# Head matmuls of 512 columns over high and low features, with the second attention's target logits taken through HBM

### What is the reference?

```python
x: [128, 64, 512]   adj: [64, 64]   W_heads: [4, 512, 512]   W_out: [2048, 512]
def _gat_heads(x, adj, W, a):
    O = W.shape[-1]
    Wh = jnp.einsum('bnf,hfo->bhno', x, W)
    f1 = jnp.einsum('bhno,ho->bhn', Wh, a[:, :O])
    f2 = jnp.einsum('bhno,ho->bhn', Wh, a[:, O:])
    e = f1[:, :, :, None] + f2[:, :, None, :]
    e = jnp.where(e > 0, e, LEAKY_ALPHA * e)
    e = jnp.where(adj[None, None] > 0, e, NEG_INF)
    attn = jax.nn.softmax(e, axis=-1)
    return jnp.einsum('bhnm,bhmo->bhno', attn, Wh)
h = jax.nn.elu(_gat_heads(enc_inputs, adj, W_heads, a_heads))
h = jnp.transpose(h, (0, 2, 1, 3)).reshape(B, N, -1)
out = _gat_heads(h, adj, W_out[None], a_out[None])[:, 0]
out = jax.nn.elu(out)
ffn = jnp.maximum(out @ w1 + b1, 0.0) @ w2 + b2
y = ffn + out
ln = (y - mu) / jnp.sqrt(var + LN_EPS) * ln_gamma + ln_beta
result = _layernorm(x + ln, axis=-1)
```

### Which lines change?

The high and the low features of a tile stand in one tensor `g_both`. `head` multiplies the high weights by both in one matmul of 512 columns, into both halves of the bank, and the low weights by the high features, 256 columns, into the first half. ScalarE copies the second half of the bank to SBUF, and VectorE adds the first half to it (`h_sum`, in memory of `attn[:, 1]`); the exponent and the last step of the ELU read the sum. TensorE's wait for the bank is for that sum and no longer for the ELU. ScalarE rounds a tile after the copy of the next one (`h_round`), and VectorE does its other work of a tile between the sum and the ELU (`between`). Inside the loop the target logits of the second attention, formerly a diagonal on GpSimd and a spread matmul, are stored to a small HBM tensor and loaded back, broadcast over the partitions; `scores2`, `exps2` and others come one tile later. The last chunk keeps the diagonal and the matmul.

```diff
@@ -117,8 +117,7 @@
...
             pass
-        g_hi = sb("g_hi", [P, NH, FT, T], F32R)
-        g_lo = sb("g_lo", [P, NH, FT, T], F32R)
+        g_both = sb("g_both", [P, 2, NH, FT, T], F32R)
         with nc.sbuf_tensor("f_buf", [P, CP, P], F32) as f_buf:
...
@@ -240,6 +241,9 @@
...
 
+        g_hi, g_lo = (g_both[:, k, :, :, :] for k in range(2))
+        h_sum = attn[:, 1, :, :, :].rearrange("p a h n -> p (a h n)").rearrange("p (k n) -> p k n", k=2)
+
         u_split = u_then_batch[:, 0:FT * 4 * NH].rearrange("p (f s k) -> p f s k", f=FT, s=2)
...
@@ -280,6 +284,7 @@
...
         has_second = lambda c: not isinstance(c, int) or c + 2 < CHUNKS
+        l_by_batch = l_mid.rearrange("a (b n) -> b a n", b=2)
         f_by_batch = f_mid.rearrange("(a b r) n -> b a r n", a=CP, b=2)
...
@@ -323,16 +328,28 @@
...
 
-            def f_from_memory(c):
+            def f2_from_memory(c):
                 sp.wait_ge(f_out, c * 16)
...
                                  f2_rows.partition_broadcast(N)).then_inc(f2_in, 16)
+
+            def f1_from_memory(c):
                 for b, rows in enumerate(both_halves):
...
                                      allow_slow_non_contiguous=True).then_inc(f1_in, 16)
+
+            def logits2_to_memory(c):
+                sp.wait_ge(logits2_done, c + 1)
+                sp.dma_start(l_mid.rearrange("a n -> n a"), logits2[:, 1, :], allow_slow_non_contiguous=True)\
+                    .then_inc(l_out, 16)
+
+            def logits2_from_memory(c):
+                sp.wait_ge(l_out, (c + 1) * 16)
+                for b, rows in enumerate(both_halves):
+                    sp.dma_start(attn2[rows, :, :], l_by_batch[b].partition_broadcast(N)).then_inc(l_in, 16)
 
...
@@ -346,7 +363,14 @@
...
                     f_to_memory(c + 1)
-                    f_from_memory(c + 1)
+                if not first:
+                    logits2_to_memory(c - 1)
+                if not last:
+                    f2_from_memory(c + 1)
+                if not first:
+                    logits2_from_memory(c - 1)
+                if not last:
+                    f1_from_memory(c + 1)
                     if has_second(c):
...
@@ -489,7 +513,7 @@
...
                 elif u == 1:
-                    after(pe, h_elu, c * TILES)
+                    after(pe, h_summed, c * TILES)
                 elif u == 2:
...
@@ -505,9 +529,9 @@
...
                 h, ot = v // OT, v % OT
-                to = h_ps[v % 2][:, 0:T]
+                both = h_ps[v % 2][:, :].rearrange("p (k n) -> p k n", k=2)
                 if 0 in parts:
-                    after(pe, h_elu, c * TILES + v - 1)
+                    after(pe, h_summed, c * TILES + v - 1)
                     if v == 1:
...
@@ -516,9 +540,11 @@
...
                     w_lo = wh_lo[:, h, ft, ot * P:(ot + 1) * P]
-                    mm(to, w_hi, g_hi[:, h, ft, :], start=ft == 0, stop=False)
-                    mm(to, w_hi, g_lo[:, h, ft, :], start=False, stop=False)
-                    last = mm(to, w_lo, g_hi[:, h, ft, :], start=False, stop=ft == FT - 1)
+                    if ft == 0:
+                        mm(both, w_hi, g_both[:, :, h, ft, :], start=True, stop=False)
+                    mm(both[:, 0, :], w_lo, g_hi[:, h, ft, :], start=False, stop=False)
+                    if ft:
+                        last = mm(both, w_hi, g_both[:, :, h, ft, :], start=False, stop=ft == FT - 1)
                 if FT - 1 in parts:
...
@@ -536,17 +562,15 @@
...
 
-            def spread2(c, in_loop):
-                pe.wait_ge(diag2_done, c + 1)
-                if in_loop:
-                    pe.wait_ge(g_lo_done, (c + 2) * GQ)
-                else:
-                    after(pe, o_elu, c * CP)
+            def spread2_last():
+                pe.wait_ge(diag2_done, 1)
+                pe.wait_ge(o_elu, LAST * CP)
                 mm(x_ps[1][:, 0:P], same_batch.bitcast(F32), attn2[:, :, :], start=True, stop=True)\
...
                 pe.wait_ge(attn2_done, c + 1)
+                after(pe, o_elu, c * CP)
                 for p in range(CP):
...
@@ -582,8 +606,6 @@
...
                     if not first:
-                        if v == 3:
-                            spread2(c - 1, True)
                         if v == 8:
...
@@ -771,23 +793,33 @@
...
 
+            def h_round(c, v):
+                act.wait_ge(h_elu, c * TILES + v + 1)
+                act.activation(h_hi[:, v % RING, :], h_full[:, v % RING, :], copy).then_inc(h_hi_done, 1)
+
             def iteration(c, par, first, last):
...
                 for v in range(TILES):
-                    act.wait_ge(h_ps_done, c * TILES + v + 1)
-                    after(act, t_done, c * TILES + v - LAG)
-                    act.activation(h_full[:, v % RING, :], h_ps[v % 2][:, 0:T], exp).then_inc(h_exp, 1)
+                    n = c * TILES + v
+                    if not first and not last and v == 2:
+                        f_cols_out(c + 1)
+                    act.wait_ge(h_ps_done, n + 1)
+                    after(act, h_elu, n - 1)
+                    act.activation(h_sum[:, v % 2, :], h_ps[v % 2][:, T:2 * T], copy).then_inc(h_low_done, 1)
+                    if v:
+                        h_round(c, v - 1)
+                    act.wait_ge(h_summed, n + 1)
+                    after(act, t_done, n - LAG)
+                    act.activation(h_full[:, v % RING, :], h_sum[:, v % 2, :], exp).then_inc(h_exp, 1)
                     if first:
...
                             wo_round(k)
-                    if not first and not last and v == 2:
-                        f_cols_out(c + 1)
                     if not first:
-                        if v == 2:
+                        if v == 3:
                             act.wait_ge(logits2_done, c)
                             t_round(c - 1, 1 - par, 0)
-                        if v == 5:
+                        if v == 6:
                             exps2(c - 1)
...
@@ -1043,10 +1073,14 @@
...
                 sc, flat = attn2[:, :, :], attn2[:, :, :].rearrange("p a n -> p (a n)")
-                dve.wait_ge(spread2_ps, c + 1)
+                at_end = isinstance(c, int) and c == LAST
+                if at_end:
+                    dve.wait_ge(spread2_ps, 1)
+                else:
+                    dve.wait_ge(l_in, (c + 1) * 32)
                 dve.wait_ge(logits2_done, c + 1)
-                tt(sc, x_ps[1][:, 0:P].rearrange("p (a n) -> p a n", a=CP),
-                   logits2[:, 0, :].unsqueeze(2).to_broadcast([P, CP, N]), ALU.add).then_inc(tail_step, 1)
+                spread = x_ps[1][:, 0:P].rearrange("p (a n) -> p a n", a=CP) if at_end else sc
+                tt(sc, spread, logits2[:, 0, :].unsqueeze(2).to_broadcast([P, CP, N]), ALU.add).then_inc(tail_step, 1)
                 dve.wait_ge(tail_step, base + 1)
...
@@ -1090,55 +1124,64 @@
...
 
+            def between(c, par, v, first, last):
+                if first:
+                    for k in wo_tiles(v):
+                        wo_rest(k)
+                if not first:
+                    if v in (1, 2):
+                        logits2_of(c - 1, 1 - par, v - 1)
+                    if v == 4:
+                        t_rest(c - 1, 1 - par, 0)
+                    if v == 5:
+                        scores2(c - 1)
+                    if v == 7:
+                        normalise2(c - 1)
+                    if v == 9:
+                        attn2_t_rest(c - 1)
+                    if v == 11:
+                        t_rest(c - 1, 1 - par, 1)
+                    if v == 12:
+                        out_elu(c - 1, 0)
+                    if v == 14:
+                        out_elu(c - 1, 1)
+                if not last:
+                    if v == (8 if first else 6):
+                        raw_scores(c + 1)
+                        leaky(c + 1)
+                    if v == (9 if first else 7):
+                        masked(c + 1)
+                    if v == (9 if first else 8):
+                        highest(c + 1)
+                        below_highest(c + 1)
+                    if v == (10 if first else 9):
+                        sums_of(c + 1)
+                    if v == (11 if first else 10):
+                        softmaxed(c + 1)
+                    if v == 13:
+                        attn_t_rest(c + 1, 0)
+                    if v == 14:
+                        attn_t_rest(c + 1, 1)
+                elif v >= TILES - FT:
+                    weights_rest(v - (TILES - FT))
+
             def iteration(c, par, first, last):
...
                 for v in range(TILES):
-
-                    dve.wait_ge(h_exp, c * TILES + v + 1)
-                    full = h_full[:, v % RING, :]
+                    n = c * TILES + v
+                    full, total = h_full[:, v % RING, :], h_sum[:, v % 2, :]
+                    early = not first and v >= 1
+                    dve.wait_ge(h_low_done, n + 1)
```

(72 more changed lines are left out.)

### What did one profiled run look like?

One profiled execution on the slowest core, in us unless ns is written; L12 is line 12 of the kernel. 1 busy time (PEld: TensorE's weight loads), 2 busy tenths in 40 slices (PEclk: granted clock), 3 DMA queues, 4 the chain that ended last, 5 costly groups with the idle time before them and its releaser, 6 DMA issues.

```text
span 2095.0 us, 43798 instructions
## 1 busy us (share of the span) xinstructions
PE 2058.5 (98%) x14895; PEld 1841.4 (88%) x14895; DVE 1414.6 (68%) x3097; ACT 952.1 (45%) x2223; POOL 785.2 (37%) x892
## 2 busy tenths in 40 slices
PE   5999999999999999999999999999999999999997
PEld 4888888888888888888888888888888889999997
DVE  4766666666666666666666666666666578888887
ACT  4544444444444444444444444444444445555554
POOL 3522222222222222222222222222222247777766
PEclk9999999999999999999999999999999999999999
DMA  7111111111111111111111111111110124344342
GB/s 288 28 38 38 37 37 37 36 36 38 40 39 38 39 36 36 36 36 36 36 36 36 36 36 36 36 36 36 36 36 27 68 81 146 124 134 137 121 147 93
DMA packets 109798, 126.56 MB, mean 60 GB/s; under 512 B 44864, under 2 KB 52928, under 8 KB 109760
## 3 DMA queue, kind: packets, MB, share of 16 engines
q1 hardware_dynamic: 109760, 126.06, 19.8%
HBM read 91.45 MB, written 34.57 MB: 60 GB/s over the span
## 4 chain that ended last, share of the span: by engine, by line
PE 96%; DVE 1%; POOL 1%; issue 1%; DMA 1%; ACT 0%; SPq 0%; POOLq 0%; DVEq 0%; ACTq 0%
PE h_ps L519 12%; PE t_ps L533 12%; PE h_ps L520 12%; PE h_ps L521 12%; PE t_ps L534 11%; PE t_ps L535 11%; PE h_ps L619 3%; PE h_ps L621 3%; PE h_ps L620 3%; PE t_ps L633 3%; PE t_ps L634 2%; PE t_ps L635 2%; PE x_ps L500 2%; PE t_ps L500 1%; PE h_ps L500 1%; PE x_ps L437 1%
## 5 line engine op out<-in xcount | busy, mean ns | idle before, releaser
L1288 POOL TENSOR_TENSOR h_lo<-h_full,h_hi 128x256 fp32r<-128x256 f32 x512 | 383.4, 749 | 1142.4 <-ACT h_hi L811 1137.6
L519 PE MATMUL h_ps<-g_hi,wh_hi 128*128 128x256 f32 x2048 | 590.6, 288 | 1.5 <-DVE g_lo L1025 0.8
L521 PE MATMUL h_ps<-g_hi,wh_lo 128*128 128x256 f32 x2048 | 578.3, 282 | 0.0
L520 PE MATMUL h_ps<-g_lo,wh_hi 128*128 128x256 f32 x2048 | 577.7, 282 | 0.0
L1100 DVE TENSOR_SCALAR h_full<-h_full 128x256 f32<-128x256 f32 x512 | 175.9, 344 | 459.5 <-ACT h_full L780 456.5
L780 ACT ACTIVATE h_full<-h_ps 128x256 f32<-128x256 f32 x512 | 196.0, 383 | 521.3 <-PE h_ps L521 518.5
L519 PEld LDWEIGHTS h_ps<-g_hi,wh_hi 128*128 128x128 f32 x2048 | 388.3, 190 | 39.7 <-DVE h_full L1102 1.2
L520 PEld LDWEIGHTS h_ps<-g_lo,wh_hi 128*128 128x128 f32 x2048 | 388.2, 190 | 29.5
L533 PE MATMUL t_ps<-wo_hi,h_hi 128*128 128x512 f32 x1024 | 412.1, 402 | 0.0
L534 PE MATMUL t_ps<-wo_lo,h_hi 128*128 128x512 f32 x1024 | 405.6, 396 | 0.0
L535 PE MATMUL t_ps<-wo_hi,h_lo 128*128 128x512 f32 x1024 | 398.9, 390 | 0.0
(11 more groups left out here) (169 smaller groups left out, 3335.3 us busy)
## 6 DMA issues: line engine op xcount, KB each, us to landing
mid<-o_buf SPq DMA_DIRECT2D x64, 256.0 KB, 2.0
o_in<-mid SPq DMA_DIRECT2D x32, 512.0 KB, 3.7
x_again<-in_x SPq DMA_DIRECT2D x32, 512.0 KB, 5.2
out<-res SPq DMA_DIRECT2D x64, 256.0 KB, 5.2
x_t_next<-in_x_t SPq DMA_DIRECT2D x62, 256.0 KB, 2.8
x_raw<-in_x SPq DMA_DIRECT2D x62, 256.0 KB, 2.9
attn<-f_mid SPq DMA_DIRECT2D x62, 128.0 KB, 4.2
wt_raw<-in_w_heads_t SPq DMA_DIRECT2D x4, 1024.0 KB, 9.2
```

What stands on the lines that cost most here:

```text
L519: mm(to, w_hi, g_hi[:, h, ft, :], start=ft == 0, stop=False)
L520: mm(to, w_hi, g_lo[:, h, ft, :], start=False, stop=False)
L521: last = mm(to, w_lo, g_hi[:, h, ft, :], start=False, stop=ft == FT - 1)
L1288: tt(h_lo[:, v % RING, :], h_full[:, v % RING, :], h_hi[:, v % RING, :].bitcast(F32), ALU.subtract)\
```

### How long did it take before?

| | before |
|---|---|
| time, median of 3 runs | 2096.22 us (2095.25 to 2096.6) |
| profiled execution, its own time | 2096.82 us |
| profiled execution, span | 2095.0 us |
| mean granted TensorE clock | 0.999 |
| TensorE busy | 2058.5 us, 98% |
| VectorE busy | 1414.6 us, 68% |
| ScalarE busy | 952.1 us, 45% |
| GpSimd busy | 785.2 us, 37% |
| head matmuls (lines 519 to 521), 256 columns | 3 x 2048, 282 to 288 ns each |
| output matmuls (lines 533 to 535), 512 columns | 3 x 1024, 390 to 402 ns each |
| exponent of a head tile (line 780, ScalarE) | x512, 383 ns |
| last step of its ELU (line 1102, VectorE) | x512, 425 ns |

### Did it help?

The kernel now needs 9.4% more time.

| | before | after |
|---|---|---|
| time, median | 2096.4 us (2095.25 to 2096.6) | 2291.95 us (2289.99 to 2295.54) |
| profiled execution, its own time | 2096.82 us | 2291.83 us |
| profiled execution, span | 2095.0 us | 2289.7 us |
| mean granted TensorE clock | 0.999 | 0.958 |
| TensorE busy | 2058.5 us | 2128.6 us |

The change makes the kernel slower: the ratio is 1.0937, 95% interval 1.092 to 1.0953, or 195.6 us.

What follows compares the result with a forecast made beforehand. TensorE, 96% of the chain, was taken as the bound; 8 to 10 us from head matmuls and 6.5 us from the spread matmul, together 14 to 16, less 2 us of hand-overs, gave 2083 us, in 2075 to 2104.

Steps and rivals of the forecast that it cites:

- That TensorE sets the end: Whole kernel: TensorE holds 96% of the chain, and the spacing of its matmul starts in the chunk loop counts.
- The logits' trip: Chunk loop, through HBM: estimated 2 us out and 4 back behind 4.2 us broadcasts, about 6 us before use.
- The case for slower: VectorE falls behind or the trip lands late; TensorE stops 1 us per chunk, 31 us, giving 2112 us; slower 0.18.
- The matmul term: Head matmuls: one start fewer saves 4 to 5 ns per feature tile, 8 to 10 us over 2048.
- The matmul that spread the logits: Leaves the loop for 31 of the 32 chunks, saving 0.21 us each, 6.5 us.
- The added work: Off the path: VectorE gets additions, 175 us on 1415; ScalarE copies, 195 us on 952; neither fills on average.
- What the forecast took for free: Head bank to ELU and rounding: earlier bank release helps, deferred rounding gets no cost; new hand-overs only 2 us.
- what the longer way does to the output matmuls: Deferred rounding lengthens the way to the output matmuls, but they follow three tiles later.
- The estimate of 2 us for new hand-overs: Whole kernel: new hand-overs take an estimated 2 us off the 14 to 16 us saved.
- VectorE's load in tiles 5 to 10: In each chunk's tiles 5 to 10, VectorE needs some 16 us against TensorE's 16.9; may fall behind.

Runs made afterwards that it cites:

- the kernel whose stops were at most 2.0 us: Changed kernel with all 256 stored elements 8 bytes apart, the loads back reading another HBM tensor; 2182.84 us against 2096.55.

### Why was the prediction wrong?

**The main cause of the measured outcome.** The second attention's target logits leave SBUF as 256 elements of 4 bytes that go side by side into 1 KB of HBM. The store takes 7.7 us (median) to land, up to 10.4, although its packets are through within about 1.5 us; with the same elements 512 bytes apart it lands in 1.6 us. VectorE waits for the loads that must follow the store, 195.1 us in 31 waits, and as the sum that releases the head bank stands behind that wait in VectorE's order, TensorE stops in every chunk. The trip alone, added to the kernel before, took 2289.69 us against 2094.65; the changed kernel without the trip took 2102.38, with it 2291.95.

**That TensorE sets the end** held for the kernel before. The change took this away: TensorE's share of the chain went from 96% to 60%.

**The logits' trip: the step that failed.** The prediction gave it 2 us out and 4 back against 6 us until use. The 6 us were right (5.9 us from the store's issue at 1036.78 us until VectorE was ready for the logits), and so were the loads back (3.7 us). The store was not: it took 7.7 us, and 10.4 in one chunk at 1037 us. With 0.6 us to issue the second load, store and loads make about 12 us against 6, which is the 6.3 us that VectorE waits on average. The forecast also left no room: 2 and 4 fill the 6 us already. These are the nearest rows of the profile before:

```profile
mid<-o_buf SPq DMA_DIRECT2D x64, 256.0 KB, 2.0
...
logits<-f_mid SPq DMA_DIRECT2D x124, 1.0 KB, 3.1
f_mid<-f_cols SPq DMA_DIRECT2D x31, 32.0 KB, 1.4
```

The two stores write rows of 2 KB and of 256 bytes; nothing before had a store of single neighbouring elements. The gathering loads of 1 KB say nothing of a store.

The Trainium skill, DMA: Bandwidth & Descriptors, section "Anatomy of one DMA — SWDGE (gpsimd) path", says that the semaphore can't be raised until the last byte is confirmed in the target memory, and that this can take surprisingly long "especially when the write target is HBM". The section is about DMAs issued from GpSimd; the store here goes out on SyncE's queue, and the trace agrees for it too: from 1042 to 1047.2 us the DMA engines carried nothing and the store's semaphore was still out. The same page, section "Specifications", says that below 512 bytes the DMA does a read-modify-write. That would fit neighbours that wait for each other, which no run here shows directly; size alone is not enough, as 4-byte writes 512 bytes apart landed in 1.6 us.

**The case for slower** was named with the right mechanism (the trip lands late, TensorE stops in each chunk) and the wrong size, 1 us a chunk. In the 1200 us between 400 and 1600 us there are 21 stops; TensorE stands 78.5 us, 3.7 us for each. It is busy for a further 109 us at a granted clock of 0.5, which costs half of that, 2.6 us for each. Together 6.3 us, and 31 x 6.3 = 195 us against 194.7 us between the two spans. The prediction had no term for the clock, which was 41% of the loss.

**The matmul term** was too small: the prediction worked out 4 to 5 ns for a feature tile from starts rounded to 10 ns, 8 to 10 us in all. Averaged over hundreds of half tiles it is 8 ns (1.406 to 1.390 us for two), 16 us. The matmul that spread the logits costs 0.22 us in a chunk, against 0.21 forecast. The added work was sized roughly right: VectorE is busy 219 us more than before (175 forecast) and ScalarE 167 us more (195 forecast), and neither fills its engine.

**What the forecast took for free** was the rest. With the trip out and all the rest of the change in, the kernel took 2102.38 us against 2094.65, ratio 1.004 (1.0026 to 1.0055), although its half tiles are faster. In a chunk of the steady loop 0.30 us, 9 us in all, is given back at the gathers, where TensorE waits for low features that VectorE makes later than before, so that the chunk is only 0.13 us shorter (51.69 against 51.82 us). The traces suggest why they come late: the ELU of a chunk's last tile, which now has a copy and a sum in front of it, ends after the next gather has begun, and ScalarE, which rounds that tile ahead of the features, waits 1.0 us for it. The prediction looked at what the longer way does to the output matmuls, and not at the next gather. The profiled spans of the two kernels are 3.9 us apart, and this adds up: the first chunk loses 4.9 us (the first result of the second attention is stored at 137.0 us instead of 132.1), the loop from there to its last stores gains 2.7 us, and from these to the very last store 1.7 us are lost (134.0 us instead of 132.3). The medians are 7.7 us apart, and the rest was not followed. The estimate of 2 us for new hand-overs was too small. VectorE's load in tiles 5 to 10, which the prediction feared, did not stop TensorE; what cost time were the passage from one chunk to the next, the first chunk and the end of the loop. Less the 6.8 us of the spread matmul, which the kernel without the trip has and the changed one has not, about 2096 us is left as an estimate for the change with a trip that costs nothing: no gain.

**What is left open.** That neighbours wait for each other in pieces of some ten elements is an inference: 256, 128 and 64 elements side by side landed in 7.7, 6.9 and 6.4 us, 256 at every second place in 3.7, 256 at 512 bytes in 1.6. Hardly any dependence on the number and a strong one on the distance fit pieces that are worked on at the same time, though the estimate from it for every second place, 4.6 us, missed. How large a piece is, and what the memory does in it, no run shows. The broadcasts behind the store are not explained either: with the elements at every second place they landed in 6.9 us, although the store itself was there after 3.7. In the four runs that changed the store's addresses or number, the loads back read another tensor and landed in 4.7 to 5.5 us instead of 3.7, so their times can't be compared with the changed kernel's to better than some 30 us; the landing times of the store can.

### What carries over to other kernels?

A small transfer is costed by its form and its direction, not by its bytes: look in the trace for a transfer of the same form to the same memory, and if there is none, take the landing time as unknown and keep what waits for it off the engine that releases TensorE (advice that no run here tried). A wait in an in-order engine costs what stands behind it; here a wait of 6.3 us on average stood ahead of a 0.42 us sum on which a later head depended. And a stop of TensorE of several microseconds is to be priced with the slow matmuls behind it, which added 70% to it here.

### What did the runs show of the hardware?

- A store to HBM of 256 single elements of 4 bytes landed in 7.7 us (median) side by side, in 3.7 us at 8 bytes from each other and in 1.6 us at 512 bytes. Broadcast loads issued right behind the store landed in 6.7 us, 6.9 us and 4.2 us in these three cases, and in 4.2 us without the store.
- After a stop of 5.09 us the granted clock of TensorE was 0.50, and 512-column matmuls started 0.43 us apart until it rose again; in the kernel whose stops were at most 2.0 us it stayed at 1.00 from 400 to 1600 us. The Trainium skill, TensorE: Matmul & The Clock Gate, section "What's actually happening", says that only half and full rate are seen; the trace agrees, the levels were 0.50 and 1.00 with mixtures only in windows that hold a change.
- Warm starts were 0.118 us apart for 256 columns and 0.233 us for 512 before; joining two of 256 to one of 512 saved 8 ns.
